# Reordered lists of all five engines, and other counts of zero matmuls on the tensor engine, in a cross-attention and local-attention kernel

### What is the reference?

```python
x = x + cross(_layernorm(x), ctx, ctx, wq, bq, wk, bk, wv, bv)   # 16 heads of 16
x = x + ffn(_layernorm(x), ...)                                  # two layers

def cross(q, k, v, ...):
    scores = einsum('bhqd,bhkd->bhqk', q @ wq + bq, k @ wk + bk) / 4
    return einsum('bhqk,bhkd->bhqd', softmax(scores), v @ wv + bv)

def _layer(x, wqkv, qs, ksc, wo, lg, lb, w1, b1, w2, b2):        # 8 heads of 64
    q, k, v = split(shift_token(x) @ wqkv)
    q, k = rotary_xpos(l2norm(q) * qs, l2norm(k) * ksc)
    x = x + local_attention(q, k, v) @ wo                        # window 128, look back 1
    h = _layernorm(shift_token(x)) * lg + lb
    a, g = split(h @ w1 + b1)                                    # 2 x 682 columns
    return x + (a * gelu(g)) @ w2 + b2
```

### What was edited?

Only the lists of stages change. The stages themselves stay, so the computation is the same. In the PE list there are now 80 matmuls of zeros where there were 55, at other places. The core of the diff, with the `warm` entries and the moves that matter most:

```diff
 CROSS = {
     "PE": [
-        ("warm", 0, 14), ("turn_x",), ("keys", 0), ("keys", 1), ("queries", 0), ("queries", 1), ("max_scores", 0), ("keys", 2), ("queries", 2),
-        ("keys", 3), ("max_scores", 1), ("queries", 3), ("xvalues",), ("max_scores", 2), ("turn_max", 0), ("warm", 3, 2), ("scores", 0, 0),
-        ("scores", 0, 1), ("warm", 99, 2), ("max_scores", 3), ("warm", 5, 2), ("turn_max", 1), ("warm", 99, 3), ("scores", 1, 0), ("warm", 99, 1),
-        ("scores", 1, 1), ("turn_max", 2), ("weigh_values", 0), ("scores", 2, 0), ("scores", 2, 1), ("weigh_values", 1), ("scores", 3, 0),
...
-        ("warm", 12, 15)],
+        ("warm", 0, 12), ("turn_x",), ("keys", 0), ("warm", 99, 1), ("keys", 1), ("warm", 99, 1), ("queries", 0), ("warm", 99, 1), ("queries", 1),
+        ("warm", 99, 1), ("max_scores", 0), ("keys", 2), ("queries", 2), ("keys", 3), ("max_scores", 1), ("queries", 3), ("xvalues",),
+        ("max_scores", 2), ("turn_max", 0), ("warm", 3, 7), ("scores", 0, 0), ("scores", 0, 1), ("max_scores", 3), ("warm", 99, 6), ("turn_max", 1),
+        ("scores", 1, 0), ("scores", 1, 1), ("weigh_values", 0), ("warm", 99, 3), ("turn_max", 2), ("scores", 2, 0), ("scores", 2, 1),
...
+        ("warm", 99, 1), ("weigh_values", 3), ("turn_out", 3), ("warm", 12, 13), ("warm", 99, 2)],
     "ACT": [
-        ("double_k", 0), ("double_k", 1), ("double_k", 2), ("double_k", 3), ("copy_x",), ("high_k", 0), ("high_k", 1), ("high_q", 0), ("high_q", 1),
-        ("high_k", 2), ("high_q", 2), ("high_k", 3), ("high_q", 3), ("high_w", 0, "k"), ("sel",), ("spread", 0), ("high_w", 0, "q"), ("low_max", 0),
-        ("copy_va",), ("cross_exp", 0), ("cross_exp", 1), ("spread", 1), ("cross_exp", 2), ("cross_exp", 3), ("low_max", 1), ("high_w", 0, "v"),
+        ("double_k", 0), ("double_k", 1), ("copy_x",), ("high_k", 0), ("high_k", 1), ("high_q", 0), ("double_k", 2), ("high_q", 1), ("double_k", 3),
+        ("high_q", 2), ("high_k", 2), ("high_k", 3), ("high_w", 0, "k"), ("high_q", 3), ("high_w", 0, "q"), ("spread", 0), ("copy_va",), ("sel",),
+        ("low_max", 0), ("cross_exp", 0), ("cross_exp", 1), ("cross_exp", 2), ("spread", 1), ("cross_exp", 3), ("high_w", 0, "v"), ("low_max", 1),
...
     "DVE": [
...
-        ("take", 14), ("take", 15), ("row_max", 1), ("row_max", 2), ("attend", 0), ("part_y", 0), ("attend", 1), ("attend", 2), ("part_y", 1),
+        ("take", 14), ("take", 15), ("row_max", 1), ("row_max", 2), ("attend", 0), ("attend", 1), ("attend", 2), ("part_y", 0), ("part_y", 1),
...
     "POOL": [
-        ("root_x", 0), ("root_x", 1), ("low_w", 0, "k"), ("high_w1", 0, "w1a"), ("low_w", 0, "q"), ("tables", 0), ("bias_x",), ("low_w", 0, "w1a"),
-        ("low_w", 0, "v"), ("root_y", 0), ("root_y", 1), ("high_w1", 0, "w1b"), ("low_w", 0, "w1b")],
+        ("root_x", 0), ("root_x", 1), ("low_w", 0, "k"), ("low_w", 0, "q"), ("low_w", 0, "v"), ("bias_x",), ("high_w1", 0, "w1a"), ("low_w", 0, "w1a"),
+        ("root_y", 0), ("root_y", 1), ("high_w1", 0, "w1b"), ("tables", 0), ("low_w", 0, "w1b")],
     "SP": [
-        ("load_w", 0, "wqkv"), ("load_w", 0, "w1a"), ("load_late",), ("load_w", 0, "w1b"), ("load_w", 0, "wo"), ("load_w", 0, "w2"),
-        ("load_w", 1, "wo"), ("load_w", 1, "w2"), ("load_w", 1, "w1a"), ("load_w", 1, "w1b")],
+        ("load_w", 0, "wqkv"), ("load_w", 0, "w1a"), ("load_w", 0, "wo"), ("load_w", 1, "w2"), ("load_w", 1, "wo"), ("load_late",),
+        ("load_w", 0, "w1b"), ("load_w", 1, "w1a"), ("load_w", 0, "w2"), ("load_w", 1, "w1b")],
 }
 LAYER = {
     "PE": [
-        ("turn_y", 0), ("turn_y", 1), ("warm", 0, 2), ("project", K, 0), ("project", Q, 0), ("project", K, 1), ("project", Q, 1), ("project_v", 0),
-        ("turn_qk", K, 0), ("project_v", 1), ("turn_qk", Q, 0), ("residual",), ("local", 0), ("turn_qk", K, 1), ("local", 1), ("turn_qk", Q, 1),
...
+        ("turn_y", 0), ("turn_y", 1), ("project", K, 0), ("project", Q, 0), ("project", K, 1), ("project", Q, 1), ("project_v", 0), ("project_v", 1),
+        ("warm", 0, 1), ("turn_qk", K, 0), ("turn_qk", Q, 0), ("local", 0), ("residual",), ("turn_qk", K, 1), ("local", 1), ("turn_probs", 0),
...
+        ("mix", 3), ("out_shifted", 3), ("out_plain",), ("warm", 2, 5), ("turn_h", 0), ("turn_h", 1), ("warm", 4, 7), ("hidden", 0), ("hidden", 1),
+        ("hidden", 2), ("hidden", 4), ("down", 0), ("hidden", 3), ("hidden", 5), ("down", 1), ("down", 2), ("down", 3), ("down", 4), ("down", 5),
+        ("warm", 3, 3)],
     "ACT": [
...
+        ("copy_o", 1), ("copy_probs", 4), ("copy_probs", 5), ("local_exp", 7), ("NEXT", "high_w", "v"), ("copy_o", 2), ("copy_probs", 6),
...
     "DVE": [
...
-        ("local_max", 0), ("local_max", 1), ("share", 0), ("local_max", 2), ("share", 1), ("local_max", 3), ("share", 2), ("local_max", 4),
+        ("local_max", 0), ("local_max", 1), ("share", 0), ("share", 1), ("local_max", 2), ("local_max", 3), ("local_max", 4), ("share", 2),
...
     "POOL": [
...
-        ("NEXT", "low_w", "k"), ("NEXT", "low_w", "v"), ("NEXT", "low_w", "q"), ("NEXT", "low_w", "w1a"), ("add_bias",), ("NEXT", "low_w", "w1b"),
-        ("NEXT", "tables")],
+        ("NEXT", "tables"), ("NEXT", "low_w", "k"), ("add_bias",), ("NEXT", "low_w", "q"), ("NEXT", "low_w", "v"), ("NEXT", "low_w", "w1b"),
+        ("NEXT", "low_w", "w1a")],
```

More of the change, by code:

```diff
@@ L164 @@
-        ("scores", 3, 1), ("turn_out", 0), ("weigh_values", 2), ("turn_out", 1), ("turn_out", 2), ("weigh_values", 3), ("turn_out", 3),
-        ("warm", 12, 15)],
+        ("warm", 0, 12), ("turn_x",), ("keys", 0), ("warm", 99, 1), ("keys", 1), ("warm", 99, 1), ("queries", 0), ("warm", 99, 1), ("queries", 1),
+        ("warm", 99, 1), ("max_scores", 0), ("keys", 2), ("queries", 2), ("keys", 3), ("max_scores", 1), ("queries", 3), ("xvalues",),
+        ("max_scores", 2), ("turn_max", 0), ("warm", 3, 7), ("scores", 0, 0), ("scores", 0, 1), ("max_scores", 3), ("warm", 99, 6), ("turn_max", 1),
@@ L166 @@
+        ("scores", 1, 0), ("scores", 1, 1), ("weigh_values", 0), ("warm", 99, 3), ("turn_max", 2), ("scores", 2, 0), ("scores", 2, 1),
+        ("weigh_values", 1), ("scores", 3, 0), ("scores", 3, 1), ("turn_out", 0), ("weigh_values", 2), ("turn_out", 1), ("turn_out", 2),
+        ("warm", 99, 1), ("weigh_values", 3), ("turn_out", 3), ("warm", 12, 13), ("warm", 99, 2)],
     "ACT": [
-        ("double_k", 0), ("double_k", 1), ("double_k", 2), ("double_k", 3), ("copy_x",), ("high_k", 0), ("high_k", 1), ("high_q", 0), ("high_q", 1),
@@ L173 @@
     "DVE": [
-        ("stats_x", 0), ("stats_x", 1), ("norm_x", 0), ("norm_x", 1), ("double_q", 0), ("low_k", 0), ("double_q", 1), ("low_k", 1), ("low_q", 0),
-        ("low_q", 1), ("take", 0), ("take", 1), ("take", 2), ("take", 3), ("low_k", 2), ("low_q", 2), ("take", 4), ("low_k", 3), ("take", 5),
-        ("take", 6), ("take", 7), ("take", 8), ("take", 9), ("low_q", 3), ("row_max", 0), ("take", 10), ("take", 11), ("take", 12), ("take", 13),
-        ("take", 14), ("take", 15), ("row_max", 1), ("row_max", 2), ("attend", 0), ("part_y", 0), ("attend", 1), ("attend", 2), ("part_y", 1),
+        ("stats_x", 0), ("stats_x", 1), ("norm_x", 0), ("norm_x", 1), ("double_q", 0), ("low_k", 0), ("low_k", 1), ("double_q", 1), ("low_q", 0),
+        ("low_q", 1), ("take", 0), ("take", 1), ("take", 2), ("take", 3), ("low_q", 2), ("low_k", 2), ("take", 4), ("take", 5), ("low_k", 3),
+        ("take", 6), ("take", 7), ("low_q", 3), ("take", 8), ("take", 9), ("row_max", 0), ("take", 10), ("take", 11), ("take", 12), ("take", 13),
+        ("take", 14), ("take", 15), ("row_max", 1), ("row_max", 2), ("attend", 0), ("attend", 1), ("attend", 2), ("part_y", 0), ("part_y", 1),
         ("part_y", 2), ("attend", 3), ("part_y", 3), ("stats_y", 0), ("stats_y", 1), ("norm_y", 0), ("norm_y", 1)],
     "POOL": [
-        ("root_x", 0), ("root_x", 1), ("low_w", 0, "k"), ("high_w1", 0, "w1a"), ("low_w", 0, "q"), ("tables", 0), ("bias_x",), ("low_w", 0, "w1a"),
-        ("low_w", 0, "v"), ("root_y", 0), ("root_y", 1), ("high_w1", 0, "w1b"), ("low_w", 0, "w1b")],
+        ("root_x", 0), ("root_x", 1), ("low_w", 0, "k"), ("low_w", 0, "q"), ("low_w", 0, "v"), ("bias_x",), ("high_w1", 0, "w1a"), ("low_w", 0, "w1a"),
+        ("root_y", 0), ("root_y", 1), ("high_w1", 0, "w1b"), ("tables", 0), ("low_w", 0, "w1b")],
     "SP": [
-        ("load_w", 0, "wqkv"), ("load_w", 0, "w1a"), ("load_late",), ("load_w", 0, "w1b"), ("load_w", 0, "wo"), ("load_w", 0, "w2"),
-        ("load_w", 1, "wo"), ("load_w", 1, "w2"), ("load_w", 1, "w1a"), ("load_w", 1, "w1b")],
+        ("load_w", 0, "wqkv"), ("load_w", 0, "w1a"), ("load_w", 0, "wo"), ("load_w", 1, "w2"), ("load_w", 1, "wo"), ("load_late",),
+        ("load_w", 0, "w1b"), ("load_w", 1, "w1a"), ("load_w", 0, "w2"), ("load_w", 1, "w1b")],
 }
@@ L187 @@
     "PE": [
-        ("turn_y", 0), ("turn_y", 1), ("warm", 0, 2), ("project", K, 0), ("project", Q, 0), ("project", K, 1), ("project", Q, 1), ("project_v", 0),
```

(30 more changed lines are left out.)

### What does the profiler show before the change?

One profiled execution on the slowest core, in us unless ns is written; L12 is line 12 of the kernel. 1 busy time (PEld: TensorE's weight loads), 2 busy tenths in 40 slices (PEclk: granted clock), 3 DMA queues, 4 the chain that ended last, 5 costly groups with the idle time before them and its releaser, 6 DMA issues. The chain is left out here.

```text
span 143.2 us, 2814 instructions; the slowest of 8 cores (142.1 to 143.2 us)
## 1 busy us (share of the span) xinstructions
PE 125.6 (88%) x926; PEld 93.1 (65%) x933; DVE 81.6 (57%) x263; ACT 86.9 (61%) x316; POOL 64.2 (45%) x62
## 2 busy tenths in 40 slices
PE   6998959997879986899888999899868898889992
PEld 2386735553349854577757997598545677679980
DVE  0657996329942998894074222429988950743502
ACT  4174678994018967998617678189569986142610
POOL 3300064799388997000034999948980000300700
PEclk9999999999999999999999999999999999999999
DMA  3924999996680562000000000200000000000002
GB/s 117 209 99 110 240 302 303 314 353 245 171 286 24 150 182 108 0 5 2 0 0 0 5 0 0 66 10 2 5 0 2 0 0 5 0 0 0 5 0 73
DMA packets 5992, 12.14 MB, mean 85 GB/s; under 512 B 606, under 2 KB 2138, under 8 KB 5978
## 3 DMA queue, kind: packets, MB, share of 16 engines
q1 hardware_dynamic: 5690, 11.62, 26.2%
q10 hardware_dynamic: 288, 0.34, 1.4%
HBM read 11.17 MB, written 0.26 MB: 80 GB/s over the span
## 5 line engine op out<-in xcount | busy, mean ns | idle before, releaser
L922 POOL TENSOR_TENSOR rstd<-veps,mhalf 128x1 f32<-128x1 f32 x8 | 4.5, 572 | 38.0 <-DVE veps L1000 35.6
L943 POOL TENSOR_TENSOR wqkv_lo<-wqkv_landed,wqkv_hi 128x1024 fp32r<-128x1024 f32 x6 | 14.3, 2388 | 15.6 <-ACT wqkv_hi L811 15.6
L529 PE MATMUL ps<-warmer 128*128 128x512 bf16 x48 | 15.6, 452 | 1.7 <-DVE warmer L989 1.2
L866 ACT ACTIVATE xprobs<-xprobs,nm 128x128 f32<-128x128 f32 (+1 forms) x32 | 14.2, 449 | 4.2 <-DVE nm L1110 3.9
L965 POOL TENSOR_TENSOR rnorm<-ssq,mhalf 128x8 f32<-128x8 f32 x8 | 14.1, 1763 | 0.7
L946 POOL TENSOR_TENSOR w_lo<-w_landed,w_hi 128x768 fp32r<-128x768 f32 (+1 forms) x8 | 13.4, 1695 | 0.1
L1154 DVE SCALAR_TENSOR_TENSOR wkq<-ps,late,gates 128x256 f32<-128x256 f32 (+1 forms) x12 | 5.6, 482 | 12.3 <-ACT gates L903 12.3
L1110 DVE CUSTOM_DVE_ANT_0 xprobs<-ps,late,rnorm 128x128 f32<-128x128 f32 (+1 forms) x32 | 11.9, 414 | 0.9 <-PE ps L680 0.5
L763 PE MATMUL ps<-w,wkq 128*128 128x256 f32 (+1 forms) x48 | 11.1, 383 | 0.0
L903 ACT ACTIVATE gates<-ps,late 128x256 f32<-128x256 f32 (+1 forms) x12 | 5.6, 471 | 8.9 <-PE ps L752 7.9
L1040 DVE TENSOR_REDUCE nmax<-ps 128x2 f32<-128x512 f32 x16 | 10.1, 682 | 1.4 <-PE ps L579 1.4
(11 more groups left out here) (128 smaller groups left out, 315.3 us busy)
## 6 DMA issues: line engine op xcount, KB each, us to landing
wqkv_landed<-in_wqkv SPq DMA_DIRECT2D x6, 512.0 KB, 5.9
w_landed<-in_w SPq DMA_DIRECT2D x2, 768.0 KB, 8.5
w<-in_w SPq DMA_DIRECT2D x2, 768.0 KB, 18.2
w_landed<-in_w SPq DMA_DIRECT2D x2, 640.0 KB, 11.3
wo<-in_wo SPq DMA_DIRECT2D x2, 512.0 KB, 16.8
late<-in_late SPq DMA_DIRECT2D x1, 976.0 KB, 14.8
xin<-in_x SPq DMA_DIRECT2D x1, 256.0 KB, 3.4
ctxT<-in_ctx ACTq DMA_DIRECT2D x1, 256.0 KB, 6.5
```

Source lines behind the costliest of these rows:

```text
L529: pe.matmul(bank.psum[at][:, :], warmer[:, 0:P], warmer[:, :], start=True, stop=True)
L866: last = act.activation(probs[:, i, at], probs[:, i, at], ACT.Exp, scale=-1.0, bias=nm[:, i, t:t + 1], accum_out=total[:, i, t:t + 1])
L943: pool.tensor_tensor(lo, raw, hi.bitcast(F32), ALU.subtract).then_inc(done["low_w"].sem, 1)
```

### What were the times without the change?

| what | value |
|---|---|
| median of 3 runs | 146.0 us (145.77 to 146.92) |
| the profiled execution | 145.1 us, span 143.2 us on the slowest core |
| spans of the eight cores | 142.1 to 143.2 us |
| mean granted clock, by core | 0.983 to 1.000 |
| PE busy | 125.6 us, 88% |
| ACT, DVE, POOL busy | 86.9, 81.6 and 64.2 us |

### Did it help?

Faster: a run takes 0.59% less time than it did.

The changed kernel takes 144.94 us, median of 19 runs, against 145.66 us for the kernel before, 19 runs beside it. The two medians are 0.72 us apart. The ratio is 0.9941, with a 95% interval from 0.9915 to 0.9967; it leaves out the executions in which the cores of one die ran long at a lower clock, or that took over 1.5% more than the fastest of their kernel (4 of the changed kernel's 19). So it is faster by 0.6%, or 0.86 us, which is clear of the noise but under 1%. The profiled execution took 144.92 us, with a span of 143.1 us on the slowest core, core 4. PE is busy 129.5 us (91%), DVE 80.2, ACT 87.1 and POOL 63.1 us.

A forecast was written before the change was run, and what follows sets the result against it. TensorE is busy for most of the span, so only the order around the few waits between stages could move the end. Terms -1.3 + 0.2 + 0.3 + 0.2 - 1.0 = -1.6 us gave 144.4 us, range 142.8 to 146.0.

The forecast's parts named there:

- the beginning of the cross attention: Up to the first maxima: two zeros cost +0.4 us, ScalarE's new order wins half back, +0.2 us net.
- the clock: Whole trace: granted clock already at its full level in every slice, so added zeros have no clock to win.
- Moving GpSimd's low parts of "v" out of the way of `attend`: End of cross attention: frees the third addition, 1.6 us off VectorE; some given back, counted as -1.3 us.
- two zeros: In front of `queries` 0, on a path without slack to the first maxima: 0.23 us each, +0.4 us.
- ScalarE's new order: Cross attention: no `high_w` between `spread` 0 and `low_max` 0 any more, winning back half of the zeros' +0.4 us.
- Shares in pairs: Each layer's attention: saves VectorE about 0.5 us of waiting, -1.0 us for both layers.
- `high_w` "v" in front of `copy_o` 2: First layer: 1.07 us of ScalarE work where 0.29 us was spare, partly hidden, so +0.3 us.
- GpSimd's later `tables` and `low_w` "w1b": Named danger: pushes the norms of keys on GpSimd by about 0.9 us; with the other dangers, 147.5 us.
- The longer runs of zeros in front of `hidden`: In the layers: the other zeros mostly fill waits, +0.1 us in each layer.

### Why was the prediction right in direction and too large in size?

The prediction was 144.4 us, 1.6 us under the time before, with a range of 142.8 to 146.0 us. It was 144.94 us, inside the range, and by the ratio 0.86 us (0.6%) under the kernel before. The likeliest class was named as faster by over 1%; it was within 1%. Two of its steps failed: the beginning of the cross attention, and the clock, which it put at nothing. On the mean core the beginning cost 0.67 us more than forecast, `attend` gave 0.44 us less, and the stretches behind the layers' attention cost 0.2 us more. Against that, the layers' attention gave 0.3 us more than forecast with its copy counted in, and the clock 0.3 us, so that the errors in part made each other good.

**The main cause.** The measured gain is that of the new lists of the two layers. On the mean core the layers take 97.66 us instead of 98.58, and 98.29 us without the two cores of the kernel before whose clock fell. With the layers' lists alone, and the cross attention's as before, they took 97.6 to 97.8 us as well, on cores at full clock. The cross attention takes 36.90 us against 36.86: it gains 0.86 us at its end and loses 0.87 us at its beginning. With the layers' lists and, of the cross attention, only the GpSimd list, it takes 36.06 us, and the kernel 144.46 us, ratio 0.9904 (0.9877 to 0.993).

**The clock, which the prediction put at nothing: this step failed.** It read the granted clock in the slices of the page, those of core 4, all at 9 tenths or more, and said that added zeros have no clock to win in that trace. Two other cores of that execution stood at a mean of 0.983, and their second layer took 1.25 us longer. In 16 executions of the kernel before, every one had one to several cores at 0.988 or less, 38 of 128 in all, and in 12 such a core was the slowest. In 18 of the changed kernel it was 9 of 144 cores, in seven executions, which took 146.01 us in the middle; the other eleven took 144.68 us. So the median of the changed kernel is that of executions without such a core. The cores that keep their clock are 0.83 us faster as well (142.60 to 141.77 us), so the fallen clock is not all of the gain; how the 0.86 us divide between the two stays open. With the layers' lists and the GpSimd list new and the rest as before, 7 of 48 cores fell, and with the GpSimd list alone 15 of 32, so the layers' lists have a part in it. Whether it is by the zeros or by the shorter waits was not separated.

**Moving GpSimd's low parts of "v" out of the way of `attend`, forecast at -1.3 us: right in mechanism, -0.86 us in size.** The third addition of `attend` fell from 1.87 to 0.29 us. But the forecast was read from the slowest core alone, where `attend` 3 came 2.18 us behind `turn_out` 3; the mean of eight cores was 1.60 us, and 0.74 is left. With the GpSimd list alone it was 0.80 us, so VectorE's own new order has little part in it.

**The beginning, forecast at +0.4 us for two zeros and -0.2 us for ScalarE's new order: this step failed.** It measured +0.87 us: +0.25 to the first maxima, +0.79 from there to `turn_max` 0, -0.17 from there to `scores` 0. The prediction saw that a `high_w` left the place between `spread` 0 and `low_max` 0, and did not ask where it went. It went in front of `spread` 0, beside the one that stood there already and now comes earlier, and both wait for a transfer whose landing differs from core to core. On four of eight cores they waited 1.1 to 2.0 us for it, and the slowest core counts. With both put behind the maxima, no core waited and that stretch was 7.45 us everywhere, as on the four cores that had not waited, so 0.50 of the 0.79 us are this wait. The other 0.29 us remain with them gone, and no run took them apart; on core 4 `low_q` 1, ahead of the first `take`, starts 0.45 us behind the first maxima matmul instead of 0.23. The time hardly followed (ratio 0.9928 against 0.9941). GpSimd's own splits then ran later and took back 0.34 us at `attend`, and in three of nine executions a core's clock fell; the six others took 144.28 us in the middle, against 144.68.

There are four single zeros ahead of the first maxima, of 0.22 us each, where the prediction counted the two in front of `queries` 0. It called that path one without slack. Taking out the four brought the first maxima only 0.26 us forward, so most of their 0.88 us did fill waits. But the loads are issued only behind `queries` 0, and so 0.34 us later; without the zeros the cross attention of one execution was 0.65 us shorter in all.

**Shares in pairs and the other reordering of the layers' attention, forecast at -0.5 us in each: -0.79 us in the second layer, -0.22 us in the first.** PE's wait of 1.3 and 1.6 us for GpSimd's scaled keys and most of the waits for `share` went, against 0.8 and 0.3 us for copies in each layer. The two layers differ for two reasons. In the kernel before, the second layer's attention took 0.37 us more than the first's from the first projection on (29.94 and 29.57 us on core 4), and the changed kernel has lost that excess. In the changed kernel the first layer takes 0.19 us more than the second (29.35 and 29.16 us). The first layer alone has `high_w` "v" in front of `copy_o` 2: `copy_o` 2 comes 0.47 us later than in the second layer, and `copy_o` 3 0.19 us later, of which 0.04 were there at `copy_o` 1. So the +0.3 us that the prediction gave to that move is about 0.15 us, by this comparison; the move was not run by itself. GpSimd's later `tables` and `low_w` "w1b", which the prediction named as a danger, cost nothing here. With the old lists of the layers they cost 0.25 us in the first layer, but with the new lists it takes 29.36 us with either GpSimd list.

**The longer runs of zeros in front of `hidden`, forecast at +0.1 us in each layer:** from the statistics to the end of each layer it was +0.24 and +0.16 us. Other entries moved there too and no run had the zeros alone, so how much of it is theirs stays open.

**What stays open.** What each of the layers' five lists gives was not separated, nor what SyncE's new order of loads does to the landings in the cross attention. The 0.5 us by which the kernel with only the GpSimd list and the layers' lists is ahead of the whole change rests on the traces (36.06 against 36.90 us in the cross attention), as the intervals of the two ratios meet.

### What carries over to other kernels?

When a list is reordered, look up where each moved entry went, not only the place that it left: work that waits for a transfer may stand behind the critical work of its engine, even if there it costs time, because the landing varies from core to core and the slowest core is the metric. Read the sum from several cores: the slowest core had 2.18 us in a stretch whose mean was 1.60. Look at the granted clock of every core and of many executions, and not at the slices of one: here it was full in those slices, and yet one core in three to four fell below it. And a change of many parts is worth splitting: here the layers' lists with GpSimd's alone took 144.46 us, and the whole change 144.94 us.

### What did the runs show of the hardware?

TensorE's clock fell, now and then, behind idle times of only 0.4 to 1.6 us. In the kernel before, core 0, second layer (window in us, its length, PE busy and number of instructions, PEld, DVE, ACT, POOL, granted clock, DMA share, GB/s):

```profile
104.00:106.00 2.00, 2.00 (x12) 1.35 (x13) 1.30 (x6) 1.26 (x5) 1.16 (x1) 0.54 0.03 8
106.00:108.00 2.00, 1.72 (x8) 1.02 (x6) 1.42 (x9) 1.04 (x3) 0.00 (x0) 0.61 0.00 0
```

PE had idled for 1.56 us up to 103.25 us, waiting for the keys, and then the granted clock was 0.54 and 0.61, close to its level of 1.2 GHz, for about 4 us. This core and core 2 needed 33.5 us for a stretch that took the other six 32.27 us, with the same idle time. So the same wait costs the clock on one core and not on another. In the kernel with only the GpSimd list new it fell at 104 us on two cores again, and behind 1.22 us of idle time ahead of `scores` 0 on two more, from 21 to 24 us. With the layers' new lists, which have no such wait at 104 us, it fell there on none of the cores that were not slow already. It also fell in a first layer, behind waits of 1.21 and 0.73 us ahead of the first projection, and once behind three of 0.73, 0.36 and 0.44 us ahead of the first maxima, where it cost that core 2.3 us. Of 19 runs of the changed kernel seven had one or two cores at a mean clock of 0.988, and took 145.87 to 147.03 us. Eleven had no core under 0.99 and took 144.04 to 145.08 us. So a short fall of the clock on one core of eight goes with 1.3 us of time (146.01 and 144.68 us in the middle), more than the whole change brings.

Where VectorE adds two tensors from SBUF beside a GpSimd instruction that reads SBUF, the addition ended about 0.15 us behind it in the three kernels looked at (before, changed, and with the two splits behind the maxima), and took 0.52 to 1.87 us for it. Alone it takes 0.29 us.
